# Two cross attention stages of 16 heads: eight weighed key tiles at a time, or two to six behind each round of half maxima

**Profile.** One profiled execution on the slowest core, in us unless ns is written; L12 is line 12 of the kernel. 1 busy time (PEld: TensorE's weight loads), 2 busy tenths in 40 slices (PEclk: granted clock), 3 DMA queues, 4 the chain that ended last, 5 costly groups with the idle time before them and its releaser, 6 DMA issues.

```text
span 487.0 us, 9921 instructions
## 1 busy us (share of the span) xinstructions
PE 458.5 (94%) x3978; PEld 373.6 (77%) x3978; DVE 318.3 (65%) x788; ACT 245.1 (50%) x494; POOL 74.5 (15%) x158
## 2 busy tenths in 40 slices
PE   8999999999778999999988999899999999999897
PEld 5778865665656877665657899789999898989797
DVE  4646699886548657987156644667867778655534
ACT  4655557666014375776612644666565665613031
POOL 5241150000142223000050036100000000001000
PEclk9999999999999999999999999999999999999999
DMA  7909108500679043000065000000000000039000
GB/s 281 410 20 213 39 0 184 101 1 2 202 267 418 21 180 88 1 1 1 1 258 218 1 2 2 1 0 1 1 0 1 3 1 0 1 133 386 2 1 5
DMA packets 10275, 42.05 MB, mean 86 GB/s; under 512 B 2642, under 2 KB 5354, under 8 KB 8042
## 3 DMA queue, kind: packets, MB, share of 16 engines
q1 hardware_dynamic: 7927, 32.58, 20.4%
q0 software_dynamic: 1728, 8.68, 4.8%
q10 hardware_dynamic: 576, 0.17, 0.2%
HBM read 34.75 MB, written 0.09 MB: 72 GB/s over the span
## 4 chain that ended last, share of the span: by engine, by line
PE 68%; DVE 14%; issue 7%; ACT 4%; DMA 3%; POOL 2%; POOLq 0%; DVEq 0%; ACTq 0%
PE banks L294 61%; PE banks L297 7%; DVE peaks L1560 3%; DMA region<-in_tree_q,leaf_no 2%; DMA region<-in_tree_f,leaf_no 1%; ACT probs L2718 1%; DVE small L2636 1%; POOL mv L419 1%; DVE nmax L555 1%; ACT probs L583 1%; DVE probs L1850 1%; DVE weights_lo L2646 1%; DVE xnT L432 1%; POOL region L1763 1%; DVE xn L406 0%
## 5 line engine op out<-in xcount | busy, mean ns | idle before, releaser
L1649 ACT ACTIVATE region<-banks 128x512 f32<-128x512 f32 x128 | 67.7, 607 | 29.1 <-PE banks L294 27.4
L1560 DVE TENSOR_REDUCE peaks<-banks 128x1 f32<-128x1024 f32 x56 | 66.3, 1220 | 4.8 <-PE banks L294 3.4
L294 PE MATMUL banks<-identb 128*128 128x128 bf16 x840 | 57.9, 219 | 0.6 <-DVE mv L402 0.6
L294 PEld LDWEIGHTS banks<-identb 128*128 128x128 bf16 x840 | 52.2, 99 | 5.2 <-issue 1.9
L2636 DVE TENSOR_REDUCE small<-banks 128x1 f32<-128x1024 f32 x32 | 39.1, 1222 | 20.7 <-PE banks L294 20.5
L2718 ACT ACTIVATE probs<-banks,nmax,rooted 128x1024 f32<-128x1024 f32 x32 | 38.4, 1204 | 24.3 <-DVE nmax L2640 23.6
L2727 ACT CAST weights_hi<-banks 128x512 fp32r<-128x512 f32 x64 | 35.0, 589 | 24.8 <-PE banks L297 22.2
L2646 DVE TENSOR_TENSOR weights_lo<-banks,weights_hi 128x512 fp32r<-128x512 f32 x64 | 41.4, 683 | 7.3 <-ACT weights_hi L2727 7.3
L297 PE MATMUL banks<-p_first,probs 128*128 128x128 f32 x321 | 44.5, 275 | 1.6 <-ACT probs L583 1.1
L297 PEld LDWEIGHTS banks<-p_first,probs 128*128 128x128 f32 x321 | 36.5, 141 | 8.1 <-ACT probs L583 2.5
L419 POOL TENSOR_TENSOR mv<-mv,half 128x1 f32<-128x1 f32 x12 | 6.6, 554 | 226.8 <-DVE mv L413 147.0
(11 more groups left out here) (512 smaller groups left out, 888.4 us busy)
## 6 DMA issues: line engine op xcount, KB each, us to landing
region<-in_w_l2f SPq DMA_DIRECT2D x1, 4096.0 KB, 15.4
region<-in_w_l3f SPq DMA_DIRECT2D x1, 4096.0 KB, 13.4
region<-in_w_b SPq DMA_DIRECT2D x1, 3076.0 KB, 14.0
values<-in_ctx SPq DMA_DIRECT2D x2, 1024.0 KB, 6.8
region<-in_w_l0f SPq DMA_DIRECT2D x1, 2048.0 KB, 19.0
keys_l1x<-shared SPq DMA_DIRECT2D x8, 256.0 KB
keys_l2x<-probsT SPq DMA_DIRECT2D x8, 256.0 KB, 5.1
region<-in_w_l3d SPq DMA_DIRECT2D x1, 2048.0 KB, 16.9
```

The costliest lines, as they stand in the source:

```text
L294: return nc.tensor.matmul(o, lhsT, rhs, start=start, stop=stop)
L1560: nc.vector.tensor_reduce(peaks[:, h // 4 % 2, i:i + 1], ps[:, 2 * a:2 * a + 2, :], AX.XY, ALU.max, negate=True).then_inc(VM.sem, VM.now(( ...
L1649: nc.scalar.activation(weighed[:, u % HELD * BANK:(u % HELD + 1) * BANK], ps[:, score_bank(u), :], ACT.Exp, scale=scale).then_inc(AP_.sem, ...
```

**Starting point.**

| What | us |
|---|---|
| median of three runs | 488.3 (488.26 to 489.03) |
| the profiled execution | 488.83 |
| its span in the trace | 487.0 |
| TensorE busy in the span | 458.5 |
| VectorE busy | 318.3 |
| ScalarE busy | 245.1 |
| `l1x`, first scoring to last sum of a quad | 72.44 to 121.08 |
| `l2x`, the same | 196.56 to 245.11 |

**Reference program.**

```python
q = (Q @ Wq.T + bq).reshape(m, -1, H, HD)          # H = 16, HD = 8
k = (K @ Wk.T + bk).reshape(m, -1, H, HD)          # K, V: the context
v = (V @ Wv.T + bv).reshape(m, -1, H, HD)
energy = jnp.einsum('mqhd,mkhd->mhqk', q, k) * SCALE
energy = jnp.where(mask == 0, jnp.float32(-1e+20), energy)
attn = jax.nn.softmax(energy, axis=3)
out = jnp.einsum('mhqk,mkhd->mqhd', attn, v)
return concat @ Wo.T + bo                          # concat: out, heads side by side
```

**Patch.** The loop over runs of eight is replaced by eleven rounds. A round is `score, peak, score, score, peak, score` and then two to six weighings, as the table `BEHIND` says; every fourth round has a turn ahead of its weighings. Then come the last four scorings of the third quad and the last turn, and the last 16 scorings in blocks of five, six and five, each behind a block of five, six and five weighings. Sixteen weighings end the list. The sums of quads 0 to 2 stand behind the last weighing in `l1x`; in `l2x` two of them stand ahead of the last block of five weighings and the third behind the last weighing. Half maximum 9 goes ahead of the first turn in both stages. On VectorE the take of quad 1 moves from ahead of the last two maxima to behind the last.

```diff
-LEAD = 14
 HELD = 16
-RUN = 8
+BEHIND = (2, 2, 2, 6, 2, 2, 4, 5, 2, 2, 3)
+LAST_BEHIND = ((5, 5), (6, 6), (5, 5))
...
+                peak(9)
                 if first:
-                    peak(9)
                     pe.wait_ge(VM.sem, VM.at((tag, 3, 0)))
                     keep(22, 4)
...
                 if first:
                     keep(20, 4)
-                else:
-                    peak(9)
-                for k, us in ((10, (0, 1, 2)), (11, (3, 4)), (12, (5,)), (13, (6, 7))):
-                    for u in us:
+                done = 0
+                for g, behind in enumerate(BEHIND):
+                    score(4 * g)
+                    peak(2 * g + 10)
+                    score(4 * g + 1)
+                    score(4 * g + 2)
+                    peak(2 * g + 11)
+                    score(4 * g + 3)
+                    if g % 4 == 3:
+                        turn(g // 4 + 1)
+                    for u in range(done, done + behind):
+                        weigh(u)
+                    done += behind
+                for u in range(final - 4, final):
+                    score(u)
+                turn(QUADS - 1)
+                scored = final
+                for i, (behind, ahead) in enumerate(LAST_BEHIND):
+                    if i == 2 and not masked:
+                        fold(0)
+                        fold(1)
+                    for u in range(done, done + behind):
+                        weigh(u)
+                    for u in range(scored, scored + ahead):
                         score(u)
-                    peak(k)
-                for d in range(last // RUN - 2):
-                    q, c = d // 2, d % 2
-                    for i in range(4):
-                        score(RUN * (d + 1) + 2 * i)
-                        peak(4 * d + LEAD + i)
-                        score(RUN * (d + 1) + 2 * i + 1)
-                        if d == last // RUN - 3 and i == 1:
-                            pe.wait_ge(VM.sem, VM.at((tag, H - 1, 1)))
-                            for early_quad in range(QUADS - 2):
-                                fold(early_quad)
-                    for u in range(RUN * d, RUN * (d + 1)):
-                        if u == RUN * d and c == 0 and q + 1 < QUADS:
-                            turn(q + 1)
-                        weigh(u)
-                for half in range(2):
-                    for u in range(last - RUN + 4 * half, last - RUN + 4 * half + 4):
-                        score(u)
-                    if half:
-                        fold(QUADS - 2)
-                    for u in range(last - 2 * RUN + 4 * half, last - 2 * RUN + 4 * half + 4):
-                        weigh(u)
-                for u in range(last - RUN, last):
+                    done, scored = done + behind, scored + ahead
+                for u in range(done, last):
                     weigh(u)
+                if masked:
+                    fold(0)
+                    fold(1)
+                fold(2)
...
-                        if q and k == 8 * q + 14:
+                        if q and k == 8 * q + (16 if q == QUADS - 2 else 14):
```

**After the run.** Faster: a run takes 0.64% less time than it did.

The changed kernel takes 486.27 us in the median of 14 runs (484.62 to 487.99), the kernel before, run beside it, 488.88 (487.7 to 493.15). The ratio is 0.9936 with a 95% interval of 0.9918 to 0.9953: 3.1 us faster, between 2.3 and 4.0; the two medians lie 2.6 apart. Forecast were a gain of 3.65 us and a median of 484.7, 1.6 less than was measured: 1.0 of it is missing in the stages, and 0.6 is the starting point, since the three runs that the forecast went by had a median of 488.3. The profiled execution took 486.45, its span is 484.6 where that of before was 487.0. Three executions of the experiments (566.7, 1119.4 and 1122.8 us) were in a slow state and are in no median and no ratio.

The account below looks back on a forecast made before the run. TensorE and VectorE wait for each other in turn; afterwards TensorE's own work bounds each stage. Gains of 2.3 (l1x) and 1.35 us (l2x) sum to 3.65: 488.83 becomes 485.2, or 484.7 from the median; range 481.6 to 487.4.

Parts of the forecast that it names:

- What bounds the kernel: TensorE and VectorE wait for each other in turn; l1x takes 47.6 us, 43.3 TensorE's own work, 4.3 waiting.
- Blocks: Per stage, 15 blocks of weighings instead of 8 add 2.45 us on TensorE, which then stops waiting for VectorE.
- Rival A: Blocks of two or three tiles cost up to what four do: 7.0 us added, 491.7 us; chance 0.08.
- Rival B: The 0.35 us per block vanishes in short blocks, VectorE bounds the stage: 8.6 us gained, 479.7; chance 0.12.
- rival C: No change: TensorE still let in late, each round waiting 0.17 us more on ScalarE, 488.3 us; chance 0.14.
- 22 half maxima, 64 scorings, 64 weighings: TensorE's own work per stage, first scoring to last weighing: 10.12, 14.72 and 13.82 us, before blocks and turns.
- Waits that remain: Fourth small minimum near 104.4 (before 105.97); then the third turn waits for GpSimd, a scoring for ScalarE: 0.5 us.
- if the third minimum is not 1 us or more early: Sign of a wrong prediction, on the third group's small minimum, which the layout put near 93.2 (before 93.43).
- Sums, l1x: Three sums of quads leave TensorE's stretch; behind the last weighing they end 0.4 us later; l1x gains 2.3.
- Sums, l2x: Two sums stay inside (0.82 us, with switch 0.9), the third goes behind the last weighing; l2x gains 1.35 us.
- The take: VectorE's take of the third place, 0.8 us, moves behind the last maximum; weighing 32 waits 0 to 0.2 us.
- Behind the stages: What follows l1x and l2x is started by the stage's own end, so a gain is carried on whole.

**Why the prediction held, and where it was off.**

- *What bounds the kernel.* Right. TensorE was let in by VectorE in the runs and let VectorE run dry in the blocks; after the change the only idle time that its rows show from the first scoring to the last weighing of l1x is the 0.22 us at 105.00. The 1.17 us per maximum is a misreading without consequence: it divides the length of a merged row by its count, and neighbours overlap there. Five in 5.75 us with one of 1.22 are 1.13 from start to start, so a round of two is nearer 2.3 us than 2.34, and TensorE's 2.60 is above both.
- *Blocks.* The price of a block (0.35 us beyond its tiles) held for blocks of two: 0.57 and 2.60 us a round. Rival A, dearer short blocks, is out for these, though a block of three does cost what one of four does. Rival B, hidden switches, is out as well: rounds don't follow one another by 2.34 us. Of rival C the sign came, loads of TensorE released by ScalarE in most rounds, and not the cost: the loads stand idle 0.41 us with it or without.
- *The term that was mis-sized* is the 0.216 us per tile in "22 half maxima, 64 scorings, 64 weighings": it holds for pairs. The odd blocks of the table, three and five, cost a whole pair for their last tile, 0.21 us each without a turn beside them. That is 0.43 us a stage, 0.86 of the 0.96 that are missing in the two: l1x's last weighing ends at 45.43 and not 44.9, l2x's at 46.21 and not 45.8. The remainder there is at most 0.1 us. The experiments with even and odd blocks show it from both sides. Rows 2 and 4 held only blocks of even size, and the line through them could not tell a price per tile from one per pair.
- *Waits that remain.* The fourth minimum came at 31.98 us behind the first scoring, 32.0 forecast; the fourth scoring waited for ScalarE as laid out (0.47 us by the distances, 0.4 forecast). The sign of being wrong, "if the third minimum is not 1 us or more early", doesn't fit the prediction's own layout: its third minimum is forecast 0.2 us early and came 0.34 early. The fourth, forecast 1.5 early, came 1.55 early; only that one can be meant.
- *Sums, l1x.* Right, 0.92 us by taking them back. But the reason holds only in the new order: alone, they bring 0.37, since they had covered a wait for ScalarE. The prediction read the old end of the stage as work without a gap and didn't see this cover; that the new order parts the scorings into fives and six is what made the full price come true, and it doesn't say so. That much is luck.
- *Sums, l2x.* Right: no difference.
- *The take.* Right as to the kernel, wrong as to its weight. I priced the move at its own 0.8 us, in rival B too; the run with the take back in its old place is 3.9 us longer per stage, 2.3 because of what the take waits for in the new order and 1.6 by the clock behind that wait.
- *Behind the stages.* "A gain is carried on whole" held within the spread: 2.7 us in the stages, 3.1 (2.3 to 4.0) in the whole. The profile alone would not show it: l2x begins 0.95 us earlier there, though l1x ends 2.01 earlier (119.07 instead of 121.08).

**What to carry to other kernels.**

When two engines hand work to and fro through two buffers, what a block of other work on one of them takes beyond what the buffers cover (here some 0.3 us) is waiting on the other. Splitting the blocks can be worth its switches, and merging them to save switches can give more back in waits than it saves, as it did here. Where a moved step waits for others, ask first where the last of what it waits for now stands: the same step was free in one order and cost 2.3 us of waiting a stage in the other, with 1.6 of low clock behind it. And price work that runs in parallel halves by its fuller half, not by its count.

**What the runs showed of the hardware.**

- Weighings of even and odd key tiles, in different column groups of TensorE, run at once: one tile between scorings took 0.55 us, two 0.57, three 0.99, four 1.00, five 1.42 and six 1.44. A turn of 128 columns, which runs in the column groups of the odd tiles, cost nothing where the even side was the fuller (1.43 us with five tiles), and 0.21 where the odd side was as full or fuller (1.63 with six tiles, 2.06 with seven that begin on an odd one).
- Between matmuls of 128 and blocks of matmuls of 32 output columns each change cost about 0.1 us: the scoring behind a block of two took 0.33 us (98.17 to 98.50), the one ahead of it 0.32 (99.88 to 100.20), others 0.23. The block itself took 0.13 us beyond its tiles.
- The granted clock of TensorE fell to its lower level for 3.4 us behind 2.19 us in which TensorE stood idle; five of eleven profiles with 1.87 to 2.54 us of idle time at that place show such a drop. With filler matmuls there, none of 12 runs shows a mean clock under 0.999. What the drop costs the kernel there stays open.
- Where it fell inside a stage, behind 2.20 us of waiting, it cost 1.6 us: five scorings took 2.44 us instead of 1.35.
